# Gated cross-attention with a routed FFN: the second half of each first pass ahead of the values, the maxima's transposes and copy later in the unit

## The diff under test

The copy of the maxima goes to ScalarE for all units from the first on (before: for units 9 and up, else VectorE), and there it stands between exponentials 3 and 4 of a unit, no longer between 2 and 3. On TensorE the second half of the first pass of the unit two ahead is issued before the values, no longer behind second-pass matmul 3; the maxima's transposes are issued behind second-pass matmul 3, no longer ahead of it.

```diff
-ACT_FROM = 9
+ACT_FROM = 1
...
                 exps(i, 1)
+                exps(i, 2)
                 if ACT_FROM <= i + 1 < UNITS:
                     qB_copy(i + 1)
-                exps(i, 2)
                 exps(i, 3)
...
                 scores_b(i, 1)
                 if i in EARLY:
                     small(EARLY[i])
+                if i + LEAD < UNITS:
+                    scores_a(i + LEAD, 1)
                 if q < 0:
                     fill(2)
                 if q >= 0:
                     values(q, r)
+                scores_b(i, 2)
                 if i + 1 < UNITS:
                     max_stack(i + 1)
-                scores_b(i, 2)
-                if i + LEAD < UNITS:
-                    scores_a(i + LEAD, 1)
                 scores_b(i, 3)
```

## What the kernel has to compute

```python
x = x + tanh(g_xattn) * attention(layernorm(x), ctx, ctx)     # 16 heads, d_k = 8
#   scores = einsum('bhqd,bhkd->bhqk', q, k) / sqrt(8); attn = softmax(scores); out = attn @ v; out @ Wo.T + bo
x = x + tanh(g_ffn) * ffn(layernorm(x))
#   rw = softmax(x.mean(tokens) @ Wr + br); top 2 experts e with weights c_e
#   y = x + sum_e c_e * (gelu(x @ W1[e] + b1[e]) @ W2[e] + b2[e]);  layernorm(y) * gamma + beta
```

## Where the time went without the edit

| | |
|---|---|
| time, median of 3 | 91.15 us (90.0 to 91.17) |
| profiled execution: its own time, and the span of its records | 90.3 us, 88.3 us |
| busy: TensorE, VectorE, ScalarE, GpSimd | 77.0, 66.4, 57.7, 44.2 us |
| granted TensorE clock | 1.000 |
| third exponential of unit 0 starts (timeline of ScalarE) | 19.08 us |
| of unit 10, of unit 14 | 47.06 us, 60.15 us |

### Profiler output for the unedited kernel

One profiled execution on the slowest core, in us unless ns is written; L12 is line 12 of the kernel. 1 busy time (PEld: TensorE's weight loads), 2 busy tenths in 40 slices (PEclk: granted clock), 3 DMA queues, 4 the chain that ended last, 5 costly groups with the idle time before them and its releaser, 6 DMA issues.

```text
span 88.3 us, 2083 instructions
## 1 busy us (share of the span) xinstructions
PE 77.0 (87%) x694; PEld 41.8 (47%) x696; DVE 66.4 (75%) x160; ACT 57.7 (65%) x120; POOL 44.2 (50%) x116
## 2 busy tenths in 40 slices
PE   4949599779799999999999999879898899999920
PEld 1238575233234342543425344234254698989910
DVE  3288579999999999898997779974634791558681
ACT  0053467466977779588997889897974664299200
POOL 6670888854576775666744631448200060722240
PEclk9999999999999999999999999999999999999999
DMA  1987999665626249062199970000000000000101
GB/s 28 290 271 146 317 395 195 123 133 112 122 59 119 59 58 121 14 119 59 33 132 252 369 288 9 0 0 0 0 0 7 0 0 0 0 4 0 33 30 59
DMA packets 14090, 8.74 MB, mean 99 GB/s; under 512 B 11648, under 2 KB 12672, under 8 KB 14080
## 3 DMA queue, kind: packets, MB, share of 16 engines
q1 hardware_dynamic: 13504, 8.02, 39.5%
q10 hardware_dynamic: 576, 0.60, 2.3%
HBM read 5.60 MB, written 0.26 MB: 66 GB/s over the span
## 4 chain that ended last, share of the span: by engine, by line
PE 54%; DVE 23%; ACT 8%; issue 6%; DMA 3%; POOL 2%; POOLq 1%; ACTq 0%; DVEq 0%
PE bankV L1014 12%; DVE nmax L674 12%; PE bankB L1002 9%; PE T L926 7%; PE pairA L977 5%; PE pairA L1063 5%; ACT pr L473 4%; DMA xs<-x_in 3%; PE pairA L1014 2%; PE bankB L1078 2%; PE pairA L1078 2%; PE bankV L1078 2%; ACT oT L428 2%; PE bankB L918 2%; PE bankB L1063 2%
## 5 line engine op out<-in xcount | busy, mean ns | idle before, releaser
L674 DVE TENSOR_REDUCE nmax<-pairA 128x2 f32<-128x1024 f32 x32 | 38.3, 1222 | 4.0 <-PE pairA L977 3.5
L473 ACT ACTIVATE pr<-bankB 128x512 f32<-128x512 f32 x64 | 35.0, 597 | 6.9 <-PE bankB L1002 6.3
L1002 PE MATMUL bankB<-qB,kT 64*128 64x256 bf16 x128 | 21.0, 272 | 1.3 <-ACT pr L473 1.1
L1014 PE MATMUL bankV<-pr,vx 128*9 128x256 f32 x224 | 17.3, 381 | 0.4 <-ACT oT L428 0.4
L977 PE MATMUL pairA<-kT,qT 64*128 64x512 bf16 x64 | 16.6, 379 | 0.6 <-DMA kT<-kst 0.5
L1002 PEld LDWEIGHTS bankB<-qB,kT 64*128 64x128 bf16 x128 | 7.2, 94 | 11.3 <-issue 4.0
L322 POOL TENSOR_TENSOR rstd<-veps,half 128x2 f32<-128x2 f32 (+1 forms) x8 | 5.0, 627 | 13.5 <-DVE veps L612 8.4
L346 POOL CAST qst<-nmax 128x4 bf16<-128x4 f32 x14 | 2.8, 201 | 15.0 <-DVE nmax L674 15.0
L530 ACT ACTIVATE pr<-pairA,b1e 128x256 f32<-128x256 f32 x12 | 5.3, 465 | 2.4 <-PE pairA L1063 2.4
L1063 PE MATMUL pairA<-h2T,w1e 128*128 128x256 f32 x24 | 6.6, 384 | 0.0
L1014 PEld LDWEIGHTS bankV<-pr,vx 128*9 128x9 f32 x224 | 3.4, 88 | 6.1 <-issue 5.9
(11 more groups left out here) (155 smaller groups left out, 133.0 us busy)
## 6 DMA issues: line engine op xcount, KB each, us to landing
w1s<-w_in SPq DMA_DIRECT2D x4, 512.0 KB, 6.9
w2s<-w_in SPq DMA_DIRECT2D x4, 512.0 KB, 6.1
cT<-ctx_in SPq DMA_DIRECT2D x2, 256.0 KB, 4.2
w<-w_in ACTq DMA_DIRECT2D x2, 128.0 KB, 3.0
xs<-x_in SPq DMA_DIRECT2D x1, 256.0 KB, 3.0
out_dram<-yo SPq DMA_DIRECT2D x4, 64.0 KB, 1.6
row<-rows_in ACTq DMA_DIRECT2D x1, 197.0 KB, 3.8
row<-rows_in ACTq DMA_DIRECT2D x1, 128.0 KB, 4.3
```

What stands on the lines that cost most here:

```text
L473: nc.scalar.activation(pr[:, q % 2, (i % 2) * 2 + j, 2 * half_:2 * half_ + 2, :], bankB[k % 2][:, :].rearrange("p (t s) -> p t s", t=2), A ...
L674: nc.vector.reduce_max(nmax[:, i, t, :], pairA[c % PAIRS][:, :, :], axis=AX.X, negate=True).then_inc(a_read, 1)
L1002: last = nc.tensor.matmul(bankB[c % 2][:, t * S:(t + 1) * S], kT[rows, i, kt * P:(kt + 1) * P], qB[rows, i % RING, :], start=True, stop=True)
L1014: last = nc.tensor.matmul(bank[32 * n:32 * n + DK + 1, first:first + S], vx[:, b * KT + kt, 4 * quad + n, :], pr[:, q % 2, n, kt, :], star ...
```

## On the chip

The edit cost 3.3% of the run time.

The change made the kernel slower: 93.64 us (median of 4, 93.11 to 94.09) against 90.64 us before in the same rounds (90.0 to 91.17); the ratio is 1.033, 95% interval 1.022 to 1.044. The profiled execution took 93.31 us with a span of 91.5 us, 3.2 us more than the 88.3 us before, at a granted clock of 1.000 in both.

A forecast was written before the change was run, and what follows sets the result against it. The prediction took the ring of waits between TensorE and ScalarE through the two B banks as the bound: from 91.15 us, +2.3 for units 1 to 10 and about 0 for units 11 to 14, giving 93.3 us, range 91.4 to 95.0.

The forecast's parts named there:

- The half and the transposes cancel: In the TensorE-ScalarE ring of waits, the transposes leave (0.21 us) and the first-pass half enters (0.23 us), with no net change.
- The copy costs 0.32 us: On ScalarE, the maxima's copy between exponentials 3 and 4 adds 0.32 us to the ring, from its start to the next exponential.
- The ring becomes 3.03 us: Spacing of units 1 to 10 rises from 2.71 to about 3.03 us; the ten take 30.3 us, +2.3.
- The late units hide the copy in part and gain from the later transposes, about 0: Units 11 to 14, already 3.27 us apart through output copies and small transposes, change by about 0.
- The way to the other side: Strongest opposing case: half overlaps matmul 2 and values for free, ring 2.8 us, late units about 3.0, time 90.1, not slower.

## Looking back

### Why the prediction came out as it did

**The main cause.** In ordinary units TensorE and ScalarE wait for each other through the two B banks. The ring of these waits runs from second-pass matmul 2 over the values, matmul 3 and exponentials 3 and 4 to the next unit's matmul 2. The change put two things into it, the half of the first pass and the copy of the maxima, and took only the maxima's transposes out. The spacing of ordinary units rose from 2.71 to 2.93 us, 1.34 us over the six spacings that the ring sets. About as much again, 1.35 us, was lost in the late units, from unit 10's third exponential to unit 15's first, where TensorE's new order costs time by itself (below).

One set of terms describes the spacing: half +0.21, copy +0.27, transposes -0.21, and -0.05 for the wait that the transposes had before and in none of the other kernels. The whole change is 2.71 + 0.21 + 0.27 - 0.21 - 0.05 = 2.93 (2.93 measured); the copy moved alone 2.93 (2.93); the half moved alone 2.87 (2.87). The -0.05 was added after both of these had come in 0.05 below what was expected. With the half put back it gives 2.72 (2.72), but there TensorE's own steps add up to 2.72 too. With the copy left out and TensorE's order that of the change, the spacing fell from 2.93 to 2.72, and TensorE ran without a wait. So it is the copy's place that lifted the spacing above that of before, after the half had eaten what the transposes gave back.

**"The half and the transposes cancel": right.** 0.21 in, 0.21 out. The half has two matmuls, one for each row half. After the change one of them ran beside matmul 2 (both started at 29.19 to 29.20 us); the other came behind it (29.42) and added its own length: the values came 0.53 us behind matmul 2, not 0.32. The Trainium skill, "TensorE: Matmul & The Clock Gate", section "Part 3: Packing small matmuls — row/col tiling", says that matmuls on different row groups run together, and that matmuls start and end in program order. The trace agrees with the first: in the run with the copy alone, matmul 3 and the half beside it started in the same 0.01 us, and matmul 3 to the values took 0.54 us with the half and matmul 4 both between. It differs on the order of starts, and the measurement decides: after the change both matmuls of the half are issued behind the two of matmul 2, yet one of them started at 29.20 us, ahead of the second of matmul 2 at 29.31.

**"The copy costs 0.32 us": right in kind, too large.** It cost 0.27 us from its start to exponential 4's (31.19 to 31.46). The 0.32 was read where the next exponential had also to wait for its bank. The second half of matmul 3, in TensorE's timeline before:
```profile
43.84 0.27 PE L1002 MATMUL bankB<-qB,kT 64*128 64x256 bf16 x1
```
It ran until 44.11 us, so the exponential could not start before that, and it started at 44.14, 0.42 behind the start of matmul 3, as it does in units without that copy on ScalarE (29.68 to 30.10). The distance between two instructions is the price of the first only where the second waits for nothing else. The Trainium skill, "ScalarE: Activation LUTs", section "What ACT_TABLE_LOAD costs", gives 186 ns plus 0.833 ns for each column where scale and bias are immediate, and an overlap of about 93 ns between neighbours. For 256 columns that is an estimate of 0.40 us and 0.31 to the next start; the trace has 0.38 and 0.27, and the trace decides.

**"The ring becomes 3.03 us": 0.10 too long.** Half of it is the copy. The other 0.05 is the step from the values to the next instruction, taken as 0.60 us and measured as 0.55 after the change. Before, the transposes stood there and waited for GpSimd to write the maxima. The forecast also took all ten spacings from unit 0 to unit 10 for the ring's, though before they averaged 2.80 us and not 2.71. Six are the ring's and rose by 0.22 each; the other four rose by 0.43 together, 0.32 of it between units 6 and 7, where output transposes stand. So units 1 to 10 took 29.75 us, not 27.98: they lost 1.77 us where 2.3 was forecast.

**"The late units hide the copy in part and gain from the later transposes, about 0": wrong, and it hid the first error.** From unit 10's third exponential to unit 15's first the kernel took 14.55 us before and 15.90 after the change, 1.35 more. The later transposes were no gain there but a loss. With the half alone moved the stretch took 14.80 us; with the half moved and the transposes later, but no copy at all in these units, 15.77; with the transposes later and the copy moved, but the half where it was before, 15.62. The copy moved alone, with TensorE's order of before, gave 15.84: the output transposes then wait for it, in unit 14 by 0.41 us, as both use bank `T0`. So the later transposes (0.97 us on top of the half) and the copy (1.29 alone) are each enough to cost about as much. Their shares in the change itself don't add up; they were not taken apart further.

What the later transposes do is to part matmul 3 from matmul 4. Before, matmul 3, the half and matmul 4 ran side by side on the two row halves and reached the values 0.54 us after matmul 3 started. Apart they take 0.32, 0.21 and 0.32. By the steps of the untouched order (0.23, 0.32, 0.55, 0.22, 0.54, 0.55) TensorE needed an estimated 2.41 us for an ordinary unit. With the half alone moved the estimate is 2.41 again, since matmuls 3 and 4 still run side by side; with the change's order and no copy it took 2.72 without a wait. In an ordinary unit of the change this stays below the ring; in the late ones, where TensorE has small transposes and projections too, it comes out. Unit 14, TensorE's timeline before, from matmuls 3 and 4 over the values and the output transposes to unit 15's matmuls:
```profile
59.73 0.40 PE L1002 MATMUL bankB<-qB,kT 64*128 64x256 bf16 x4
60.05 0.62 PE L1014 MATMUL bankV<-pr,vx 128*9 128x256 f32 x8
60.60 0.66 PE L926 MATMUL T<-ident,oT 128*128 128x128 f32 x4
61.19 0.49 PE L1002 MATMUL bankB<-qB,kT 64*128 64x256 bf16 x4
```
The same stretch after the change:
```profile
62.22 0.39 PE L1002 MATMUL bankB<-qB,kT 64*128 64x256 bf16 x2
62.54 0.28 PE L926 MATMUL T<-identb,qst 128*128 128x128 bf16 x2
62.75 0.39 PE L1002 MATMUL bankB<-qB,kT 64*128 64x256 bf16 x2
63.07 0.62 PE L1014 MATMUL bankV<-pr,vx 128*9 128x256 f32 x8
63.62 0.66 PE L926 MATMUL T<-ident,oT 128*128 128x128 f32 x4
64.21 0.40 PE L1002 MATMUL bankB<-qB,kT 64*128 64x256 bf16 x4
```
No row waits, and the stretch is 1.99 us long, not 1.46: the transposes (0.21) and a matmul 4 that no longer runs beside matmul 3 (0.32) now lie between matmul 3 and the values. With the half put back, where the transposes still lie behind matmul 3, the stretch was 1.99 us too (60.32 to 62.31); with the half alone moved and the transposes ahead of matmul 3, unit 15's first exponential came 1.46 us after unit 14's third, as before. For units 11 to 13 the order's part is read from the stretch's totals alone.

So the time of 93.64 us lay close to the 93.3 forecast partly by luck. Two misses cancelled in part: units 1 to 10 lost 0.5 us less and the late ones 1.35 us more than was said. The forecast's own terms, 91.15 + 2.3, make 93.45 us and not 93.3. And before measured 90.64 us in the same rounds, not the 91.15 from which the forecast started: the time rose by 3.0 us where 2.15 was forecast.

**The way to the other side** (the half costs nothing, a ring of 2.8 us, late units at about 3.0) did not come: the half alone took the spacing from 2.71 to 2.87 us, and units 11 to 14 took 3.48 us each on average, not 3.27 as before.

### What to carry to other kernels

When two engines hand banks to each other, write down the ring of waits and ask of each moved instruction whether it stands in the ring or in the hole beside it: here a copy of 0.38 us was free in ScalarE's hole and on VectorE, and cost 0.27 us a unit between the two exponentials. Then write down the second-longest ring, or the busy engine's own steps, for the units that carry extra work, since a change that is harmless below the longest ring comes out where another one takes over. Matmuls on different row halves that stood side by side must be paid in full once something is put between them: here transposes that were moved out of the ring cost TensorE an estimated 0.31 us a unit (2.72 against 2.41).

### What the runs showed that was not expected

TensorE's plain work for a unit depends on the neighbours in its order: with the same matmuls it was an estimated 2.41 us with matmuls 3 and 4 side by side and 2.72 us with the transposes between them. Matmuls on different row halves needn't start in the order in which they are issued (29.20 us ahead of 29.31). And the releaser named in a row need not be the limit: with the copy moved alone the profile named the copy as the end of TensorE's idle time (0.19 us in each unit), while the next matmul, 0.49 us later and not 0.23, was held by exponential 4.
